# The attention's residual moved to GpSimd, mixing layer 6 ahead of the second norm's centre, four score blocks masked before the running maximum

## What was changed

The function `turn` of GpSimd gets the flag `mix`. In turns 2 to 7 GpSimd first multiplies `HR` by the column `out_scale`, once ScalarE has squared it, then multiplies by the inverse root as before, and then adds the product to `h`. In those turns VectorE's fused multiply and add (`scalar_tensor_tensor`) is gone; in turns 8 and 9 it stays. On TensorE and ScalarE layer 6 follows layer 5 at once, ahead of the centre, its squares and the exponentials of the attention. VectorE masks score blocks 0 to 3, then does four scans of the running maximum, and masks blocks 4 and 5 only after the product `IK` and the first scan of `NN`. The semaphore `t1` of the plain pass, which these inputs do not take, is folded into `lf2`.

```diff
 # GpSimd
-            def turn(it, att, late, plain=False):
+            def turn(it, mix, att, late, plain=False):
...
+                if late and mix and not plain:
+                    for h in range(2):
+                        pool.wait_ge(s["sqo_out"], 2 * l + h + 1)
+                        nc.gpsimd.tensor_scalar(HR[:, hs(h)], HR[:, hs(h)], out_scale, None, ALU.mult)\
+                            .then_inc(hr_scaled, 1)
                 if late and not last_late:
                     for h in range(2):
+                        if mix and not plain:
+                            pool.wait_ge(hr_scaled, 2 * l + h + 1)
                         pool.wait_ge(s["rr_out"], 2 * l + h + 1)
                         nc.gpsimd.tensor_tensor(RSL[:, hs(h)], HR[:, hs(h)], RSL[:, hs(h)], ALU.mult)\
                             .then_inc(s["y_out"], 1)
+                if late and mix and not plain:
+                    for h in range(2):
+                        pool.wait_ge(s["y_out"], 2 * l + h + 1)
+                        nc.gpsimd.tensor_tensor(hh(l, h), RSL[:, hs(h)], hh(l, h), ALU.add).then_inc(s["h2_out"], 1)
 # ScalarE
                 if mix:
                     relu(it, 5)
+                    relu(it, 6)
                 if late:
...
-                if mix:
-                    relu(it, 6)
                 if late:
 # TensorE
                 if mix:
                     layer(it, 5, buf, late)
+                    layer(it, 6, buf, late)
                 if late:
                     for h in range(2):
...
                 if att and not plain:
                     scores(a, (4, 5))
-                if mix:
-                    layer(it, 6, buf, late)
 # VectorE
                 if att and not plain:
-                    scores(a, range(0, 2))
-                    running_max(range(0, 2))
+                    scores(a, range(0, 4))
...
-                if late:
+                if late and (plain or not mix):
                     for h in range(2):
                         dve.wait_ge(s["y_out"], 2 * l + h + 1)
                         nc.vector.scalar_tensor_tensor(out=hh(gl, h), in0=RSL[:, hs(h)], scalar=out_scale,
                                                        in1=hh(gl, h), op0=ALU.mult, op1=ALU.add)\
                             .then_inc(s["h2_out"], 1)
-                if att and not plain:
-                    scores(a, range(2, 4))
                 if mix:
                     relu(it, 5)
                 if att and not plain:
-                    running_max(range(2, 4))
+                    running_max(range(SB))
...
-                    scores(a, range(4, 6))
                     for c in range(2):
                         nc.vector.tensor_tensor(rowsof(IK[:, hs(c)], C), in_chunk(SQ[:, :], c), in_chunk(K[:, :], c), ALU.mult)\
...
                         .then_inc(s["nn_first"], 1)
+                    scores(a, range(4, 6))
```

More of the change, by code:

```diff
@@ L261, in build @@
         q = {n: sem("plain_" + n) for n in (
-            "proj_mm", "f", "i", "o", "k", "q", "v", "softplus", "lf", "li", "m", "t1", "lf2", "lg",
+            "proj_mm", "f", "i", "o", "k", "q", "v", "softplus", "lf", "li", "m", "lf2", "lg",
             "fs", "is", "eu", "ik", "u", "nn", "nq", "hr_cleared")}
@@ L273, in after @@
                 engine.wait_ge(semaphore, count)
+        hr_scaled = sem("hr_scaled")
         range_max, range_mm, range_all, wide_ready = (sem(n) for n in ("range_max", "range_mm", "range_all", "wide_ready"))
@@ L447, in att_plain @@
                 nc.gpsimd.tensor_tensor(rowsof(LF_UT[:, :]), rowsof(LF_UT[:, :]), M3[:, :, 0:T], ALU.add)\
-                    .then_inc(q["t1"], 1)
-                pool.wait_ge(q["t1"], g + 1)
+                    .then_inc(q["lf2"], 1)
+                pool.wait_ge(q["lf2"], 2 * g + 1)
                 nc.gpsimd.tensor_tensor(rowsof(LF_UT[:, :]), rowsof(LF_UT[:, :]), M3[:, :, 1:MW], ALU.subtract)\
@@ L497, in turn @@
                             .then_inc(s["feat_out"], 1)
[L499 to L502, removed]
+            turn(1, True, True, False)
+            for it in range(2, G):
+                turn(it, True, True, True)
+            turn(G, False, True, True)
             def plain_turn(it, mix, att, late, plain):
                 if att or late:
-                    turn(it, att, late, plain)
+                    turn(it, mix, att, late, plain)
             def clear_feat():
@@ L598, in att_plain @@
                     nc.scalar.activation(V[:, hs(h)], QB[h][:, :], ACT.Identity, bias=col("bv")).then_inc(q["v"], 1)
-                act.wait_ge(q["lf2"], g + 1)
+                act.wait_ge(q["lf2"], 2 * g + 2)
                 nc.scalar.activation(RS_FS[:, :], LF_UT[:, :], ACT.Exp).then_inc(q["fs"], 1)
```

## The computation

```python
# 1. mixer: 8 steps in two directions
for _ in range(8):
    up = relu(a + shift_r(up) @ W2.T + b2)
    down = relu(a + shift_l(down) @ W2.T + b2)
h = relu(c + shift_r(up) @ W4.T + b4 + shift_l(down) @ W4.T + b4)
# 2. attention on layernorm(h): a scan over tokens with state M, n, m
m_next = maximum(lf + m, li)                 # running maximum
i_s, f_s = exp(li - m_next), exp(lf + m - m_next)
M = f_s[:, :, None] * M + i_s[:, :, None] * (vt[:, :, None] * kt[:, None, :])
n = f_s * n + i_s * kt
out = sigmoid(op) * (M @ qt) / max(|n . qt|, 1e-6)
h = h + out / sqrt(mean(out * out) + 1e-8) * norm_scale      # the attention's residual
# 3. experts on layernorm(h): relu(bn(. @ W1)), relu(bn(. @ W2)), @ Wo, weighed by a softmax
h = h + ffn(layernorm(h))
```

## The kernel as it stood

| what | value |
|---|---|
| median of 3 runs | 570.88 us |
| the profiled execution, and its span | 571.19 us, 569.4 us |
| TensorE busy | 533.9 us (94%) |
| VectorE busy | 401.1 us (70%) |
| ScalarE busy | 378.9 us (67%) |
| GpSimd busy | 142.5 us (25%) |
| share of TensorE in the chain that ended last | 70% |
| mean granted TensorE clock | 0.973 |

### Profiler output for the unedited kernel

One profiled execution on the slowest core, in us unless ns is written; L12 is line 12 of the kernel. 1 busy time (PEld: TensorE's weight loads), 2 busy tenths in 40 slices (PEclk: granted clock), 3 DMA queues, 4 the chain that ended last, 5 costly groups with the idle time before them and its releaser, 6 DMA issues.

```text
span 569.4 us, 11816 instructions
## 1 busy us (share of the span) xinstructions
PE 533.9 (94%) x4698; PEld 239.6 (42%) x4698; DVE 401.1 (70%) x699; ACT 378.9 (67%) x671; POOL 142.5 (25%) x156
## 2 busy tenths in 40 slices
PE   6999979999999999999999998885999999999995
PEld 5534434444454454454454442342543333333331
DVE  6348768957967967967967955955268888667665
ACT  1668659849859859859859859947344554555551
POOL 9400300250160160160160160160032322313210
PEclk8999989999999999999999999979699999999998
DMA  3450000000000000000000000000001221221122
GB/s 70 86 96 2 1 22 1 2 22 2 1 22 1 2 22 2 1 22 2 1 1 2 1 2 1 0 2 5 3 1 24 33 39 23 35 39 20 20 38 39
DMA packets 41146, 10.05 MB, mean 18 GB/s; under 512 B 39669, under 2 KB 39837, under 8 KB 41085
## 3 DMA queue, kind: packets, MB, share of 16 engines
q1 hardware_dynamic: 39941, 8.32, 8.3%
q0 software_dynamic: 768, 0.69, 0.6%
q10 hardware_dynamic: 376, 0.21, 0.2%
HBM read 4.62 MB, written 4.59 MB: 16 GB/s over the span
## 4 chain that ended last, share of the span: by engine, by line
PE 70%; DVE 17%; ACT 5%; issue 5%; DMA 1%; ACTq 0%; DVEq 0%
PE TB L839 12%; PE QB L1209 9%; PE TB L971 9%; PE TB L979 5%; PE TB L949 4%; PE QB L979 4%; PE QB L874 3%; PE QB L894 3%; PE TB L821 3%; PE QB L901 3%; PE QB L918 2%; PE TB L901 2%; DVE U L1309 2%; DVE AT L1328 2%; ACT LF_UT L656 2%
## 5 line engine op out<-in xcount | busy, mean ns | idle before, releaser
L839 PE MATMUL TB<-U,w2T 64*64 64x512 f32 x896 | 146.8, 608 | 4.6 <-DVE U L1309 4.3
L551 ACT ACTIVATE U<-TB 128x512 f32<-128x512 f32 x176 | 96.7, 596 | 49.6 <-PE TB L821 49.2
L772 ACT ACTIVATE E<-TB,bn_t 128x512 f32<-128x512 f32 x112 | 70.8, 683 | 68.0 <-PE TB L971 68.0
L821 PE MATMUL TB<-X,w_in 42*64 42x512 bf16 x512 | 75.0, 388 | 4.3 <-DMA X<-x_parts_by_row 2.8
L971 PE MATMUL TB<-XN,fw 64*64 64x512 f32 x512 | 69.8, 600 | 4.0 <-issue 3.7
L839 PEld LDWEIGHTS TB<-U,w2T 64*64 64x64 f32 x896 | 49.2, 135 | 43.6 <-issue 18.1
L1309 DVE TENSOR_SCALAR U<-TB 128x512 f32<-128x512 f32 x80 | 52.4, 685 | 17.2 <-PE TB L821 17.2
L874 PE MATMUL QB<-XC_IS,wproj 64*64 64x512 f32 x384 | 61.6, 604 | 2.9 <-ACT LI L665 2.7
L1209 PE MATMUL QB<-E,fwo 64*64 64x512 f32 x224 | 58.0, 590 | 0.8 <-DVE E L1639 0.8
L1209 PE MATMUL QB<-E,fwo_sw 64*64 64x512 f32 x224 | 57.3, 590 | 0.0
L476 POOL TENSOR_TENSOR RSL<-HR,RSL 128x512 f32<-128x512 f32 x14 | 17.6, 1279 | 144.7 <-ACT RSL L683 144.7
(11 more groups left out here) (252 smaller groups left out, 948.1 us busy)
## 6 DMA issues: line engine op xcount, KB each, us to landing
result<-V SPq DMA_DIRECT2D x64, 64.0 KB, 1.8
X<-x_parts_by_row SPq DMA_DIRECT2D x45, 48.0 KB
XN<-in_ffn_v SPq DMA_DIRECT2D x2, 256.0 KB, 4.6
XN<-in_ffn_g SPq DMA_DIRECT2D x2, 256.0 KB, 7.9
x_parts_by_row<-XN SPq DMA_DIRECT2D x3, 112.0 KB, 2.8
fw<-in_ffn_W POOLq DMA_DIRECT2D x2, 128.0 KB, 3.9
XN<-in_x SPq DMA_DIRECT2D x1, 224.0 KB, 2.8
X<-x_parts_by_row ACTq DMA_DIRECT2D x3, 48.0 KB
```

The lines of the kernel that those rows point to most:

```text
L551: nc.scalar.activation(U3[:, 2 * j:2 * j + 2, 1:T + 1], rowsof(TB[j][:, :]), ACT.Relu)\
L772: nc.scalar.activation(H1[i % 2][:, k, :], TB[k][:, :], ACT.Relu, bias=bn_t[:, 0, p:p + 1]).then_inc(b["h1"], 1)
L821: mm = pe.matmul(TB[j][half[out_half], :], w_in[D * r:D * r + KA, 0, :], XB[D * r:D * r + KA, buf, 512 * j:512 * j + 512], start=(k == 0), ...
L839: pe.matmul(TB[j][half[r ^ (j in SWAPPED[k, late])], :], w2T[half[r], D * r:D * r + D], U3[half[r], 2 * j:2 * j + 2, 2 * down:2 * down + T ...
```

## On the chip

The kernel now needs 0.61% more time.

The changed kernel took 576.26 us (median of 20 runs, 570.90 to 579.58) against 570.74 us before (20 runs). The ratio of the undisturbed runs is 1.0061, with a 95% interval of 1.0035 to 1.0086. The profiled execution took 577.34 us, with a span of 575.6 us (before: 571.19 and 569.4). The change made the kernel slower; 567.8 us had been forecast.

The account below looks back on a forecast made before the run. TensorE was taken to bound turns 2 to 7; of 1.2 us a turn in waits, 0.35 to 0.6 would return, 2 to 3.6 us over six turns. Taking 3.1 us gave 567.8 us, range 565.4 to 570.4.

Parts of the forecast that it names:

- What bounds the kernel, and what can be won: Turns 2 to 7: TensorE bounds, 94% busy; its waits at the centre product are worth at most 1.2 us a turn.
- GpSimd delivers in time: Turns 2 to 7: GpSimd's two adds end near 234.6 us, before the centre starts near 235.8 with layer 6 first.
- VectorE sheds 1.38 us a turn: Turns 2 to 7: moving the residual to GpSimd takes 1.38 us a turn off VectorE.
- The masks of score blocks 4 and 5: Turns 2 to 7: behind IK and a scan, they end about when the logarithm does, costing TensorE little beyond it.
- ScalarE's logarithm: Turns 2 to 7: the value projection's next wait; it ends near 240.7 instead of 241.14, limiting gain to 0.35-0.6 us a turn.
- Everything outside turns 2 to 7: Turn 8 gains nothing and the rest of the kernel stays as before.
- Turn 8: In turn 8 VectorE sets the pace with the same work in another order: nothing gained.
- The strongest way to the other side: Turns 2 to 7: waits for squares and masks add to 1.7 us against 1.2 saved; 573.9 us (slower by over 0.5%: 0.09).

## Review

### Why the prediction was wrong

The main cause: GpSimd's new add runs beside VectorE's scans of the running maximum, and the two hold each other up. In turns 2 to 7 four scans took 3.67 us instead of 2.43 (4.03 in turn 2). That made the masks of score blocks 4 and 5 late, and TensorE waited 0.98 us a turn for them. With the add cut down to one column and everything else kept, the scans took 2.43 us, that wait vanished, a turn took 41.70 us instead of 42.70 (42.79 before the change), and the kernel took 565.98 us, 0.991 of before, instead of 576.26 us. So with the residual on neither engine the new order gains 1.09 us a turn, and the add took 1.00 of it back. The steady turns were still 0.09 us faster than before; that the kernel came out slower, and not equal, is due to the start, the first turns and the clock. Of the 6.2 us between the two profiled spans, 2.49 lie ahead of the forget gate of turn 1, 2.76 between it and that of turn 2, 0.28 in the next turn, -0.44 in the five steady ones and 1.1 from turn 8 on.

Point by point:

- **What bounds the kernel, and what can be won: right.** TensorE's waits were said to be worth 1.2 us a turn; with the add cut down to one column, 1.09 us came back.
- **GpSimd delivers in time: right, and beside the point.** The add ended at 240.33 us, TensorE's centre followed at 240.91 without a wait. What was never asked is what the add does to the engine it was taken from. The claim that VectorE sheds 1.38 us a turn was wrong: it shed 1.38 and gained 1.24 us of longer scans. With the residual put back on VectorE and the new order kept, a turn took 42.79 us, as before the change, and TensorE waited 1.07 us for the same masks; that kernel, whose start is as before too, took 571.70 us, no different from before. The new order alone thus gains nothing in a turn.
- **The masks of score blocks 4 and 5, moved behind `IK` and a scan, were to end at about the same moment as ScalarE's logarithm and to cost TensorE little beyond it: the step that failed.** They did end at about the same moment, at 245.27 us against 245.40. But TensorE needs them first: eight products of scores (245.41 us) come ahead of the value projection (246.27 us) that waits for the logarithm, so that masks this late cost 0.98 us a turn. With the add cut down to one column they ended 1.11 us earlier, counted from the start of layer 5, and TensorE did not wait. With them moved back ahead of `IK`, the add kept, VectorE waited 1.19 us for the scores instead, and a turn took 42.9 us. The trace of before had the price of the overlap: in turn 8 GpSimd's product overlaps the scans, and two of them take 2.03 us instead of 1.26. Its timeline there:

```profile
357.10 2.51 POOL L476 TENSOR_TENSOR RSL<-HR,RSL 128x512 f32<-128x512 f32 x2 [18.32 <-ACT RSL L683]
...
358.71 2.03 DVE L1459 TENSOR_TENSOR_SCAN M<-decay,LI 128x256 f32<-128x256 f32 x2
```

- **ScalarE's logarithm was to limit the gain to 0.35 to 0.6 us a turn: mis-sized.** From the start of layer 5 to the end of the logarithm it took 9.94 us before (231.20 to 241.14) and 8.85 us after (236.55 to 245.40), 1.09 us less and not 0.35 to 0.6. The sum, which put the end near 240.7 us, had added durations end to end; in the trace each such instruction starts about 0.1 us before the one ahead has ended, and layer 6 started 2.20 us behind layer 5, not 2.39.
- **Everything outside turns 2 to 7 was put at nothing: wrong.** Up to the forget gate of turn 2 the changed kernel lost 5.25 us, more than the whole gain forecast. Turn 1 has no residual to wait for, so there the new order only delays: 29.82 us instead of 28.87 from its first forget gate exponential to VectorE's half of the mixer's last ReLU. With turn 1 in the old order it was 28.86 us, and the kernel took 573.32 us, 1.2 us less than the changed one at the same mean clock.
- **Turn 8 was put at nothing too: nothing shown against it.** With VectorE's order there put back the kernel took 577.54 us (four runs), no faster at the same clock.
- **The start of turn 2 was not looked at.** There TensorE waits for VectorE, which prepares the experts' weights. GpSimd's new scaling of `HR` runs beside that: the weights' products took 1.66 us instead of 1.29, a short instruction ahead of them 0.46 instead of 0.17, and TensorE's wait grew from 4.3 to 4.9 us. Behind it the mean granted clock from 78 to 96 us was 0.81 instead of 0.91; that is 3.6 us more at 1.2 GHz instead of 2.4 (18 x 0.10 x 2), in which a busy TensorE does 1.8 us less work. With turn 2's residual alone back on VectorE the wait was 4.3 us, the clock 0.91, and the kernel 573.46 us. That the longer wait brings the lower clock is likely and not shown: with turn 1 in the old order the wait was 4.9 us and the clock 0.91.
- **The strongest way to the other side** was foreseen as two waits that add up, squares and masks. Only the masks came, and for a reason not named: the scans ahead of them were stretched.

Of the 5.25 us, 2.49 were lost at the very start, ahead of the forget gate of turn 1: VectorE's first cast took 3.29 us instead of 0.93. A wait that keeps GpSimd's memsets off it brought it to 1.01 us and the kernel to 573.80 us; among runs with a mean clock of 0.970 that is 0.9 us less than the changed kernel. The long cast (3.29 to 3.46 us) was there in the changed kernel and in the five variants that keep GpSimd's new work and lack that wait; where GpSimd does no residual at all, its program as before, the cast took 0.91 us.

Part of the loss is clock alone. Over all its runs the changed kernel's mean granted clock was 0.9688, that of the kernel before 0.9738 (29 runs beside the variants). At the same clock the two lie closer: at 0.970, 574.7 to 574.9 us against 572.2 to 573.2. The mean times differ by 4.2 us (575.5 against 571.3), so roughly half is time at 1.2 GHz. Part of that lies at the start of turn 2. What decides the clock between turn 8 and the experts stays open: from 360 to 425 us it was 0.87 before, 0.84 in the changed kernel, and 0.84 to 0.92 in the others that keep the new order of turn 8. The kernels with turn 1 in the old order, with turn 2's residual on VectorE, and with the wait at the start (medians 573.3 to 573.8 us) have intervals that overlap the changed kernel's, so what they repair is read from the stretches in the traces and from runs at equal clock, not from the medians alone.

The Trainium skill, "SBUF — State Buffer", section "SBUF: two separate sides", says that VectorE and GpSimd share one pair of ports, which one of them holds for a whole instruction, and that a VectorE instruction with two inputs in SBUF takes part in this against a GpSimd instruction that reads SBUF. The trace agrees in the main: both inputs of the scan lie in SBUF, and from 238.38 us on, 2.43 us of scans and some 1.56 us left of the add took 3.66 us, nearer their sum of 3.99 than 2.43. (The 1.56 is an estimate: 0.95 us had gone by, and the add alone is taken to need the 2.51 us of the product of the same size.) As 3.66 is less than the sum, the two were not held apart all the time. The masks read one of their two inputs from PSUM; four of them took 1.94 us with GpSimd's product and add beside them, and 1.95 us in turn 1, where GpSimd stood idle: they do not show the effect.

### What to carry to other kernels

Work moved from VectorE to GpSimd is only gone from VectorE if it does not stretch what VectorE does in that time. Here scans and products that read two operands from SBUF were stretched, and masks that read one of them from PSUM were not; look in the trace of before for a place where the two already overlap and take the stretched duration from there. A new order that pays in the steady turns has to be costed in the first and last turns as well, where the wait that it removes may not exist. When steps are summed to find the next limit, take their distance from start to start.

### What the runs showed of the hardware that was not expected

- One VectorE cast of 128x64 was held for a whole run of GpSimd memsets, not for one: 3.29 us against 1.01 us when the run was interrupted, and it ended at 6.04 us. In the kernel before the same cast took 0.93 us and ended at 3.65, with the first of the memsets, though the next one started within 0.02 us of the same moment. What decides which of the two is let in there was not found.
- A wait longer by 0.6 us may cost far more than itself. In three profiles TensorE waited 4.3 us at the start of turn 2, and the clock from 78 to 96 us was 0.91; in the six with 4.9 us it was 0.81 five times and 0.91 once. Nine profiles do not show that the wait is the cause.
- A short VectorE instruction with one input, the change of sign of a 128x8 tile, took 0.46 us instead of 0.17 in the six profiles in which GpSimd's scaling of `HR` had just begun beside it.
- GpSimd's multiplication by a column takes longer than its product of two tiles: 3.10 us for two of 128x512 against 2.52.
